# Q of two groups ahead of K and V, weight loads behind the first transposes, and wd and wp moved in single pieces between two phases

**Profile.** How to read it: one execution, slowest core, us unless ns; L and a number is a source line. 1 busy time by engine, 2 the same in 40 slices (tenths; PEclk the granted TensorE clock), 3 DMA queues, 4 the chain that set the end, 5 groups by cost and what they waited for, 6 DMA issues and landing times.

```text
span 1656.5 us, 26465 instructions; the slowest of 8 cores (1643.8 to 1656.5 us)
## 1 busy us (share of the span) xinstructions
PE 1468.5 (89%) x7488; PEld 692.0 (42%) x7488; DVE 1158.2 (70%) x1852; ACT 733.1 (44%) x1210; POOL 999.5 (60%) x675
## 2 busy tenths in 40 slices
PE   0488888887887749999999999999999999999997
PEld 0133333333333314454445444544444444444443
DVE  1487877787883437777777777777777777777764
ACT  3266556666555414443444344434443444343221
POOL 3366656566665436676667666756775676666443
PEclk9899999999999979999999999999999999999999
DMA  9986686897884494455444544554455445544432
GB/s 173 230 224 187 194 212 177 214 217 182 212 209 96 92 166 102 95 105 120 88 95 107 119 88 95 109 117 89 94 111 115 91 94 110 114 92 91 89 75 53
DMA packets 400369, 217.02 MB, mean 131 GB/s; under 512 B 341344, under 2 KB 375136, under 8 KB 399712
## 3 DMA queue, kind: packets, MB, share of 16 engines
q1 hardware_dynamic: 388736, 198.55, 53.7%
q0 software_dynamic: 2272, 8.39, 3.6%
q10 hardware_dynamic: 9216, 8.39, 1.6%
HBM read 110.15 MB, written 47.97 MB: 95 GB/s over the span
## 4 chain that ended last, share of the span: by engine, by line
PE 62%; DVE 11%; issue 8%; DMA 6%; ACT 5%; POOL 4%; SPq 4%; ACTq 0%; DVEq 0%; POOLq 0%
PE psGU L714 36%; PE psD L690 18%; PE psGU L742 6%; DVE Y L358 4%; POOL O L384 3%; DVE Y L360 3%; DVE bscale L340 2%; SPq L450 2%; ACT expo L957 2%; DMA X<-x 2%; DMA xqf<-O 1%; ACT xqf L904 1%; PE psGU L768 1%; DMA qfm_d<-qst 1%; PE psGU L744 1%
## 5 line engine op out<-in xcount | busy, mean ns | idle before, releaser
L384 POOL TENSOR_TENSOR O<-Y,bscale 128x768 bf16<-128x768 f32 (+1 forms) x196 | 367.9, 1877 | 308.0 <-DVE Y L360 308.0
L376 ACT ACTIVATE psC<-Y 128x512 f32<-128x512 f32 (+1 forms) x392 | 218.5, 574 | 501.6 <-POOL Y L367 325.4
L367 POOL TENSOR_TENSOR Y<-Y,brs 128x1024 f32<-128x1024 f32 (+1 forms) x127 | 237.0, 1866 | 265.7 <-DVE brs L351 262.7
L714 PE MATMUL psGU<-wgT_q,xqf 128*128 128x512 bf16 (+1 forms) x1536 | 338.9, 364 | 28.3 <-DMA xqf<-O 18.7
L714 PE MATMUL psGU<-wuT_q,xqf 128*128 128x512 bf16 (+1 forms) x1536 | 336.1, 362 | 0.0
L690 PE MATMUL psD<-wdT_q,hqfm 128*128 128x512 bf16 x1408 | 326.1, 380 | 1.5 <-DMA hqfm<-O 1.5
L360 DVE SCALAR_TENSOR_TENSOR Y<-psC,Y 128x512 f32<-128x512 f32 (+1 forms) x392 | 260.5, 665 | 41.6 <-DVE Y L358 0.9
L358 DVE SCALAR_TENSOR_TENSOR Y<-psC,Y 128x512 f32<-128x512 f32 (+1 forms) x392 | 257.1, 656 | 43.5 <-ACT psC L376 39.5
L714 PEld LDWEIGHTS psGU<-wgT_q,xqf 128*128 128x128 bf16 x1536 | 149.4, 98 | 184.0 <-issue 32.9
L714 PEld LDWEIGHTS psGU<-wuT_q,xqf 128*128 128x128 bf16 x1536 | 150.6, 98 | 154.9 <-issue 1.7
L690 PEld LDWEIGHTS psD<-wdT_q,hqfm 128*128 128x128 bf16 x1408 | 135.4, 98 | 154.4 <-issue 3.5
(11 more groups left out here) (70 smaller groups left out, 1312.9 us busy)
## 6 DMA issues: line engine op xcount, KB each, us to landing
X<-x SPq DMA_DIRECT2D x63, 512.0 KB, 4.8
out<-X SPq DMA_DIRECT2D x32, 512.0 KB, 2.7
W<-wg SPq DMA_DIRECT2D x22, 512.0 KB, 5.0
W<-wu SPq DMA_DIRECT2D x22, 512.0 KB, 5.8
xhc<-xnfm_d SPq DMA_DIRECT2D x64, 128.5 KB, 2.7
W<-wd SPq DMA_DIRECT2D x16, 512.0 KB, 6.8
qfm_d<-qst ACTq DMA_DIRECT2D x64, 128.0 KB, 3.4
xnfm_d<-xnfm SPq DMA_DIRECT2D x8, 1024.0 KB, 6.3
```

What stands on the lines that cost most here:

```text
L367: g.sig(g.e.tensor_tensor(yv(n)[:, 0:width].rearrange("p (b k) -> p b k", k=16), src.rearrange("p (b k) -> p b k", k=16), brs[:, n % 2, 0: ...
L376: a.sig(a.e.activation(c[:, 0:w], yv(n)[:, lo:lo + w], AF.Abs, scale=SHIFT), s_abs)
L384: g.sig(g.e.tensor_tensor(O[:, n % 3, 0:width].rearrange("p (b k) -> p b k", k=16), yv(n)[:, 0:width].rearrange("p (b k) -> p b k", k=16), ...
L714: ins = e.matmul(psGU[:, 2 * pr + k, 0:cw], xqfm[j % 2][:, kc, :], w[:, kc, c0:c0 + cw], start=(kc == 0), stop=(kc == KC - 1))
```

**Timings so far.**

- time, median of 3 runs: 1655.79 us (1655.72 to 1663.39)
- the profiled execution: 1658.06 us, span of its slowest core (core 1) 1656.5 us, of the others 1643.8 to 1655.7 us
- busy share of that span: TensorE 89%, VectorE 70%, GpSimd 60%, ScalarE 44%
- first matmul, core 1: at 51.89 us
- first unit of the second group: at 120.28 us
- first matmul of the second phase: at 554.51 us
- matmuls of the second tile begin: at 608.24 us
- mean granted TensorE clock, core 1: 0.979

**Task.**

```python
xn = layernorm(x)                              # x: 16 x 2048 x 1024, float32
q, k = elu(xn @ Wq.T) + 1, elu(xn @ Wk.T) + 1  # 16 heads of 64
v = xn @ Wv.T
kv_state, k_state = k^T v, sum of k            # of each sequence and head
attn = (q kv_state) / max(q k_state, 1e-6)
local = conv3(xn)                              # depthwise, 3 taps
s = (attn + local) @ Wp.T + bp
gate, up = fp4(xn) @ fp4(Wg).T, fp4(xn) @ fp4(Wu).T    # 1024 -> 2816
ffn = fp4(silu(gate) * up) @ fp4(Wd).T                 # 2816 -> 1024
out = x + s * silu(ffn)
# fp4: blocks of 16 along the last axis, each scaled by max|.|/6 and rounded to a grid
```

**Patch.**

1. Order of the units: the 16 Q units of the first two groups come first, then the 16 K and V pairs of those groups (`kkvv`); groups 2 to 7 are ordered as they were. The points at which sums, statistics, normalisation and transposes of later tiles are issued move accordingly (`sums_at`, `stats_at`, `norm_at`, `turn_at`).
2. GpSimd issues the loads of the second half of wq only once the first four transposes have landed (and both loads of wk behind them), where it issued them before; the loads of wv come at units 5 and 6.
3. At the end of the first phase the first four `turn_wd` come at units 11, 14, 17, 20 of the last group in place of 10, 12, 14, 16, and a store of the conv result comes one unit later.
4. At the start of the second phase `turn_wd` 8, 10, 12 stand ahead of the tile loop in place of between the transposes of h and of the next xn; 14, 16, 18, 20 follow one by one, behind the transpose of xn, of h (second part), of the attention, and of h (third part), in place of all four together.
5. The four loads of wp go out in steps (one, one, two) between the jobs of tile 0, in place of all four together.

```diff
--- before.py
+++ after.py
@@ -138,27 +138,50 @@
 
     def unit(u):
 
         g_, l = u // UPG, u % UPG
-        if g_ in (0, NG - 1):
+        if u < 2 * UPG:
+            if u < 16:
+                return "q", u, 0, u // 8
+            return "kkvv"[u % 4], (u - 16) // 4, u % 2, (u - 16) // 16
+        if g_ == NG - 1:
 
             if l < 8:
-                return "q", l, 0
-            return "kkvv"[(l - 8) % 4], 4 * g_ + (l - 8) // 4, l % 2
+                return "q", 8 * g_ + l, 0, g_
+            return "kkvv"[(l - 8) % 4], 4 * g_ + (l - 8) // 4, l % 2, g_
         i, r = l // 6, l % 6
-        return ("q", 2 * i + r // 3, 0) if r % 3 == 0 else ("kv"[r % 3 - 1], 4 * g_ + i, r // 3)
+        return ("q", 8 * g_ + 2 * i + r // 3, 0, g_) if r % 3 == 0 else ("kv"[r % 3 - 1], 4 * g_ + i, r // 3, g_)
 
     kq_before = [0] * (NU + 1)
     v_before = [0] * (NU + 1)
-    last_of = {}
+    first_of_group, last_of_group, last_of = {}, {}, {}
     for u in range(NU):
-        kind, i, h = unit(u)
+        kind, i, h, g_ = unit(u)
         kq_before[u + 1] = kq_before[u] + (kind != "v")
         v_before[u + 1] = v_before[u] + (kind == "v")
         last_of[kind, i] = u
-
-    def states_after(u):
-
-        return [i for i in range(max(0, 4 * (u // UPG) - 1), 4 * (u // UPG) + 4) if last_of["v", i] + 2 == u]
+        last_of_group[g_] = u
+        first_of_group.setdefault(g_, u)
+    states_after = {last_of["v", i] + 2: i for i in range(NT - 1)}
+    sums_at, stats_at, norm_at, turn_at = {}, {}, {}, {}
+    for i in range(4, NT):
+        g_, k = i // 4, i % 4
+        if g_ == 1:
+            u0, at = 0, ((0, 1, 3, 4), (1, 4), (2, 3, 5, 6), (2, 3, 5, 6))
+        elif g_ == 2:
+            u0, at = UPG, ((0, 2, 11, 13), (3, 14), (9, 10, 16, 17), (10, 11, 17, 18))
+        else:
+            u0, at = (g_ - 1) * UPG, ((0, 2, 9, 11), (3, 12), (5, 6, 14, 15), (6, 7, 15, 16))
+        sums_at.setdefault(u0 + at[0][k], []).append(i)
+        norm_at.setdefault(u0 + at[2][k], []).append(i)
+        turn_at.setdefault(u0 + at[3][k], []).append(i)
+        if k % 2:
+            stats_at.setdefault(u0 + at[1][k // 2], []).append(i // 2)
 
 
     order = []
@@ -445,7 +468,7 @@
                 g_ = i // 4
                 y.wait_ge(s_xn, i + 1)
                 if g_ >= 2 and i % 4 == 0:
-                    y.wait_ge(s_u, UPG * (g_ - 1))
+                    y.wait_ge(s_u, last_of_group[g_ - 2] + 1)
                     y.wait_ge(s_dxn[g_ % 2], g_ // 2)
                 y.sig(e.dma_start_transpose(out=xnfm[g_ % 2][:, :, (i % 4) * P:(i % 4 + 1) * P], in_=xnb[:, i % 2, :]),
                       s_tx[i % 2])
@@ -523,14 +546,13 @@
             halo = 0
             for u in range(NU):
                 g_, l = u // UPG, u % UPG
-                if g_ + 1 < NG:
-                    if l in (6, 7, 15, 16):
-                        turn_xn(4 * (g_ + 1) + (6, 7, 15, 16).index(l))
-                        if nload < NT + 2:
-                            load_x(nload)
-                            nload += 1
-                    if l == 20:
-                        store_xn(g_ + 1)
+                for k in turn_at.get(u, []):
+                    turn_xn(k)
+                    if nload < NT + 2:
+                        load_x(nload)
+                        nload += 1
+                if g_ + 1 < NG and l == 20:
+                    store_xn(g_ + 1)
                 for n in unit_slots.get(u, []):
                     slot(n)
                 if g_ and l in (5, 13) and halo < 2 * n_seq:
@@ -538,17 +560,17 @@
                     y.sig(e.dma_start(out=xnfm_d[:, :, sq, col:col + PAD], in_=kvblk[:, 0, :, 0:PAD]), s_halo)
                     halo += 1
                 if g_ == NG - 1:
-                    if l in (10, 12, 14, 16):
-                        turn_wd(l - 10)
                     if l == 0:
                         y.wait_ge(s_halo, 2 * n_seq)
                         load_xhc(0)
                         load_xhc(1)
-                    if l % 3 == 2:
-                        q = l // 3
-                        store_loc(q)
-                        if q + 2 < CLEAD:
-                            load_xhc(q + 2)
+                    if l % 3 == 2 and l // 3 + 2 < CLEAD:
+                        load_xhc(l // 3 + 2)
+                    if l in (11, 14, 17, 20):
+                        turn_wd((l - 11) // 3 * 2)
+                    if l % 3 == 0 and l:
+                        store_loc(l // 3 - 1)
+            store_loc(CLEAD - 1)
 
             while nload < NT + 2:
                 load_x(nload)
@@ -584,21 +606,24 @@
             load_q(1)
             for q in range(CLEAD, min(CLEAD + 2, NC)):
                 load_xhc(q)
+            for gk in (8, 10, 12):
+                turn_wd(gk)
             for j in range(NT + 1):
                 if j:
                     turn_h(j - 1, 2)
+                if j == 1:
+                    turn_wd(20)
                 if j < NT:
                     load_loc(j)
                     turn_h(j, 0)
-                    if j == 0:
-                        for gk in (8, 10, 12):
-                            turn_wd(gk)
                     if j + 1 < NT:
                         n = job_x(j + 1)
                         y.wait_ge(s_out, n + 1)
                         if j >= 1:
                             y.wait_ge(s_gu, NH * j)
                         y.sig(e.dma_start_transpose(out=xqfm[(j + 1) % 2][:], in_=O[:, n % 3, :]), s_ot[n % 3])
+                    if j == 0:
+                        turn_wd(14)
                     q = CLEAD + 2 * j
                     if q < NC:
                         store_loc(q)
@@ -610,12 +635,13 @@
                 if j < NT:
                     turn_h(j, 1)
                     if j == 0:
-                        for gk in range(14, DC, 2):
-                            turn_wd(gk)
+                        turn_wd(16)
                     y.wait_ge(s_att, j + 1)
                     if j:
                         y.wait_ge(s_p, j)
                     y.sig(e.dma_start_transpose(out=xam[:], in_=att[:]), s_tat)
+                    if j == 0:
+                        turn_wd(18)
                     q = CLEAD + 2 * j + 1
                     if q < NC:
                         store_loc(q)
@@ -646,21 +672,20 @@
 
             t.wait_ge(s_c0, 7)
             for u in range(NU):
-                g_, l = u // UPG, u % UPG
-                kind, i, h = unit(u)
+                kind, i, h, g_ = unit(u)
                 xg = xnfm[g_ % 2]
                 if u >= 4:
                     b = u - 4
                     t.wait_ge(s_kq, kq_before[b + 1])
                     t.wait_ge(s_ve, v_before[b + 1])
-                if l == 0:
+                if u == first_of_group[g_]:
                     for k in range(2):
                         t.wait_ge(s_tx[k], 2 * g_ + 2)
                 if kind == "q":
-                    if g_ == 0 and l % 2 == 0:
-                        t.wait_ge(s_wq[l // 2], 1)
+                    if g_ == 0 and i % 2 == 0:
+                        t.wait_ge(s_wq[i // 2], 1)
                     for kc in range(KC):
-                        ins = e.matmul(ubank(u), wq[:, i, kc, :], xg[:, kc, :], start=(kc == 0), stop=False)
+                        ins = e.matmul(ubank(u), wq[:, i % KC, kc, :], xg[:, kc, :], start=(kc == 0), stop=False)
                 else:
                     w, s_wx = (wk, s_wk) if kind == "k" else (wv, s_wv)
                     if i == 0:
@@ -673,8 +698,8 @@
 
                     ins = e.matmul(ubank(u), frac[:], ones[:], start=False, stop=True)
                 t.sig(ins, s_u)
-                for k in states_after(u):
-                    state(k)
+                if u in states_after:
+                    state(states_after[u])
 
 
             def down(j, s, c0, c1):
@@ -798,7 +823,7 @@
                 second_half(n)
             nq = 0
             for u in range(NU):
-                kind, i, h = unit(u)
+                kind, i, h, _ = unit(u)
                 if kind != "v":
                     m = kq_before[u]
                     v.wait_ge(s_ex, m + 1)
@@ -955,10 +980,10 @@
                     if m >= 2:
                         a.wait_ge(s_kq, m - 1)
                     a.sig(e.activation(expo[:, m % 2, :], ubank(u), AF.Exp, bias=mone[:]), s_ex)
-                if l and unit(u - 1)[0] == "q":
+                if u and unit(u - 1)[0] == "q":
                     a.wait_ge(s_kq, kq_before[u])
-                    oc = unit(u - 1)[1]
-                    a.sig(e.dma_start(out=qfm_d[:, oc, g_ * 512:(g_ + 1) * 512], in_=qst[:, nq % NQ, :]), s_qs[nq % NQ])
+                    gq, oc = unit(u - 1)[1] // KC, unit(u - 1)[1] % KC
+                    a.sig(e.dma_start(out=qfm_d[:, oc, gq * 512:(gq + 1) * 512], in_=qst[:, nq % NQ, :]), s_qs[nq % NQ])
                     nq += 1
                 for n in unit_slots.get(u - 1, []):
                     abs1(n - 2, 1)
@@ -969,13 +994,11 @@
```

(35 more changed lines are left out.)

**Estimate beforehand.** The prediction took TensorE's standing still at the start and at the change of phase as what the change shortens: 1655.8 - 10 (start) - 15 (change of phase) = 1631 us, range 1617 to 1645.

**Outcome.** Change in run time: +1.8%.

The changed kernel takes 1687.87 us (median, 1681.93 to 1698.36), the kernel before beside it 1658.49 us: ratio 1.0181, 95% interval 1.012 to 1.0241, so about 30 us slower. The profiled execution took 1681.93 us; its slowest core (core 5) spans 1680.4 us, the fastest 1656.0 us, where before the cores lay between 1643.8 and 1656.5 us.

What follows compares the result with a forecast made beforehand.

Steps and rivals of the forecast that it cites:

- Held-back loads let the first transposes through: At the start: holding back wq and wk loads frees the transposes; first matmul near 32 us, up to 20 us sooner.
- The 16 Q units give TensorE work while wk and wv arrive: At the start: Q units fill TensorE's time during those loads; 10 us of 20 kept at the first phase's end.
- The DMA engines are full in the first 80 us: At the start: DMA share 1.06, same bytes, VectorE needs early Wd before emptying the first bank; not all 20 us stays.
- The 18.71 us wait for the next tile's xn goes: At the change of phase: tile 1's transposed xn lands before TensorE needs it; 18.7 us less about 4 new, 15 us.
- The strongest way to the other side: At the start: 16 Q units wait for store buffers, losing some 16 us; with new phase-change waits 1666 us; slower 0.06.

**Why the prediction was wrong.**

The forecast was 1631 us, 25 us less than before; the kernel took 1687.87 us beside 1658.49.

**The main cause.** Two parts of the change meet, and the loss takes both. The new order puts eight Q units of the second group directly behind the eight of the first. They need four more tiles loaded, summed, normalised and transposed, and on the slowest core this chain issues its last transpose only at about 85 us. Before, unit 24 was the first to need these tiles. And the loads of wv were placed at units 5 and 6, just beside the last two of these transposes; such a converting load and a transpose slow each other. On the slowest core the last transpose then took 23.7 us to land, and TensorE stood 40.66 us. The times as shares of the kernel before, with 95% intervals:

| | |
|---|---|
| with both (the changed kernel) | 1.0181 (1.012 to 1.0241) |
| the order kept, the loads of wv behind these transposes | 1.0026 (0.9998 to 1.0054) |
| the order and its points of normalisation put back, wv left at units 5 and 6 | 0.996 (0.9933 to 0.9986) |

**The share of each.** With the loads of wv behind them, the last transpose took 3.5 us, TensorE stood 19.09 us, and unit 8 came 4.1 us later than in the kernel before in place of 20.7. So most of that delay is the loads beside the transposes. The order is what makes TensorE wait for them: with it put back, the first of the two transposes beside wv still took 13.3 us, and no matmul waited for it. It costs some 11 us even with wv moved (1.0026 against 0.996): the remaining wait, and Q units whose stores now run beside wv. At unit 48, where two groups are done in either order, the latest of the eight cores was 27.2 us behind the kernel before with the change, 9.1 us behind with wv moved, and 4.0 us ahead with the order put back. On the four cores that lost most, the second load of wv also took longer (21.3 to 28.4 us, on the others 12.6 to 13.3); why on these cores isn't settled.

**Step by step.**

- *Held-back loads let the first transposes through, and TensorE starts near 32 us in place of 52.* Right: 29.2 us on average, before 50.0.
- *The 16 Q units give TensorE work while wk and wv arrive; 10 us of the 20 are kept.* This step failed. Half of this work had no input yet. The forecast priced the units by their weights and stores and never asked when tiles 4 to 7 would be there. The 11.8 us by which unit 0 was sooner had turned into 20.7 us of delay by unit 8, the first of the second group.
- *The DMA engines are full in the first 80 us and VectorE must have the early Wd first, and so only a part can stay.* Right, and stronger than it was priced. Of the 20.8 us by which the first matmul was sooner, 9.0 were gone by unit 0, behind two waits of VectorE for loads of Wd (6.73 and 8.10 us on core 5). With the order put back, unit 0 came 12 us sooner, unit 8 13 us, unit 16 only 2.5 us. With wv loaded earlier as well, unit 48 came at 182.1 us, where the kernel before has 182.3. In both runs what one load gained another lost (on core 5 TensorE waited 14.8 us for wv in the first, VectorE 10.45 us for one load of Wd in the second), so even without the order there were at most 2 or 3 us to win, not 10. The kernel with the order put back took 0.996 of the time before, the one with only the change of phase 0.9965: the earlier start brought nothing that these times show.
- *The 18.71 us wait for the next tile's xn goes, for some 4 us of new waits: 15 us.* The wait went, but both terms were mis-sized. The 18.71 us were those of core 1; cores 0 and 5 had waited 11.9 and 12.2 us, and the mean from the first silu of tile 0 to that of tile 1 fell by 13.1 us (29.9 in place of 43.0). The new waits were 13.2 us in tile 1, not 4. The later turns of Wd and a transpose of h now run beside loads of wp, and one turn's issue did not get on for 17.78 us. With the loads of wp put behind the turns of Wd it took 2.88 us, TensorE waited 7.8 to 11.0 us for wp instead, and the way from the first silu of tile 0 to that of tile 2 took 75.2 us in place of 79.6. The change of phase alone gave 0.9965 (0.9942 to 0.9988), some 6 us, not 15; inside the changed kernel no gain of it is seen (1.0181 with it; 1.0103, 1.0057 to 1.015, with only the start changed; the intervals overlap).
- *The strongest way to the other side: three store buffers slow 16 Q units in a row.* The size of the loss at the start was near what it named (16 us), but not the cause. On the slowest core the eight Q units of the second group followed each other every 2.2 us once their input was there, with their stores landing in 1.7 to 4.2 us. Where the loads of wv ran beside these units, in the run with wv moved, three stores took 13 to 14 us, and there TensorE waited 4.71 us for the buffers. The 13.74 us that this way was priced from are such a store, beside the loads of wv of the kernel before.

**How it was to be seen before.** The trace before already showed the slow transposes. The forecast took the 21.65 us for the issue of the third and fourth transposes, held *behind* the loads of wq and wk, and so for a wait that goes when these are moved. It is the issue of the fourth alone. The third was issued at 24.33 us in 1.51 us, ahead of the loads of wk, and still took 26.4 us to land, the longest of the first eight on core 1:

```profile
24.33 1.51 SPq L450
25.93 21.65 SPq L450
```

```profile
DMA to landing us min/median/max: 3.1/6.3/26.4
```

So a transpose already issued was slow *beside* these loads, and that moves with the loads to whichever transposes run beside the next ones. The DMA view of core 5 of the changed kernel shows the same mixture from 88 to 104 us, and then a stretch without any converting load, 70 to 76 us:

```profile
DMA packets 904, 1.19 MB, mean 74 GB/s; under 512 B 759, under 2 KB 777, under 8 KB 790
...
q1 hardware_dynamic: 752, 0.24, 56.2%
q0 software_dynamic: 128, 0.93, 31.2%
```

```profile
DMA packets 1852, 2.24 MB, mean 373 GB/s; under 512 B 1181, under 2 KB 1350, under 8 KB 1852
...
q1 hardware_dynamic: 1667, 2.07, 98.3%
```

With the packets of wv (q0) beside those of the transpose (q1), the engines are 88% busy and move 74 GB/s; from 70 to 76 us a transpose runs too, beside plain loads, and they move 373 GB/s.

The Trainium skill, "DMA: Bandwidth & Descriptors", section "Queues, rings and completion order", says that each DMA engine takes turns between the queues that have work, one whole packet at a time. By that rule a queue of small packets gets on slowly beside a queue of large ones. The two views agree with it in direction, with 0.93 MB in 128 packets on q0, 7 KB each, and 0.24 MB in 752 packets on q1, 0.3 KB each. That this is the whole mechanism no run here shows; nor does one tell whether the conversion, the packet size or the second queue makes the difference, as no load was tried without converting.

**What to carry to other kernels.**

Work that is moved forward to fill a gap needs its inputs moved forward too: before units are reordered, read from the trace when the last input of the first moved unit is issued, and count the wait from there. A transfer that slows others is not cured by being moved, it slows whatever runs beside it next; put it beside transfers that nothing waits for. And where the DMA engines are full from the start, as here, an earlier first matmul may be worth nothing by itself: compare the time of a later unit, not that of the first.

**What the runs showed of the hardware.**

- In the changed kernel the last two transposes of the second group, beside the converting loads of wv issued by GpSimd, took 8.9 to 28.2 us to land over the eight cores, and their issue was held for up to 23.9 us, with everything behind it in that queue. With the loads behind them they took 3.0 to 3.6 us, issued in 1.2 to 1.3 us. Not every such neighbour costs that much: the first transpose of the kernel before, beside loads of wq, took 6.87 us.
- The load suffers as well: the last load of wp landed after 27.5 us on core 5 with the transposes beside it. With the turns of Wd out of their way all four took 5 to 12 us.
- After its last matmul before the wait, at 69 us, TensorE of core 5 had a granted clock of 0.50 (1.2 GHz) from 80 to 104 us. The first eight matmuls after the wait took 3.57 us and the next eight 2.48 us, where eight take 1.89 us a few units later, at a granted clock of 1.00 (2.4 GHz): about 2.3 us on top of a wait of 40.66 us.
